# Fewer, larger and earlier GpSimd instructions around a quantised feed-forward stage

### What is the reference?

```python
# layer 3: _L0_ffn_ref, on the normalised rows
h = bit_linear(x, w1)                  # rows rounded to int8 levels, weights to -1, 0, 1
h = depthwise_conv1d(h.transpose(0, 2, 1), conv_w, conv_b)   # 3 taps, padding 1
h = silu(h.transpose(0, 2, 1))
x = x + bit_linear(h, w2)
# layer 4: _L1_xattn_ref
xn = layernorm(ctx, gm, bm); ln = layernorm(latents, gl, bl)
q = ln @ Wq
k, v = split(concatenate([xn, ln]) @ Wkv)
out = softmax(q k^T * 8) v
x = x + out @ Wout
```

### What does the change do?

`pre_conv` is zeroed as a whole by one memset of 128 x 1028 elements, in place of two memsets of the edge columns (2 elements each for a partition); its semaphore counts to 1 in place of 2. The memset of `scale_rows` loses its wait for `diag_ready` and moves from ahead of the split of the key/value weights to behind the row scales of stage 4 (`twice_scale`). The low part of the query weights is one instruction of 128 x 2048 in place of four of 128 x 512, and no longer waits for `hq_ready`; TensorE waits for a count of 1 in place of 4.

```diff
--- before.py
+++ after.py
@@ -552,7 +552,7 @@
         retire("dve", (w_shifted, 2 * W_CHUNKS), (xq_shifted, TT), (h_scaled, HB), (h_conv, 2 * HB), (hq_scaled, HB // HQ),
                (hq_ready, HB // HQ), (diag_ready, 2), (w_clipped, 2 * W_CHUNKS), (s3_x, TT))
         retire("pool", (s4_init, 6), (a4_lo, DT), (cT_rest, (KCHUNKS - 1) * KT),
-               (w_gained, DT), (wkv_high, DT), (wkv_low, DT), (wq_low, DT))
+               (w_gained, DT), (wkv_high, DT), (wkv_low, DT), (wq_low, 1))
         w5_loaded0, w5_loaded1, wo5_loaded = again("dma", "w5_0", "w5_1", "wo5")
         w5_loaded = [w5_loaded0, w5_loaded1]
         p5_mm, n5_sum, s5_sim, a5_T, o5_mm, s5_out = again("pe", "mm", "sum", "sim", "aT", "o", "out")
@@ -931,11 +931,8 @@
 
 
             ln_scales(2)
-            nc.gpsimd.memset(pre_conv[:, :, 0:1], 0.0).then_inc(edge_zero, 1)
-            nc.gpsimd.memset(pre_conv[:, :, T + 1:T + 2], 0.0).then_inc(edge_zero, 1)
-
-            pool.wait_ge(diag_ready, 1)
-            nc.gpsimd.memset(scale_rows[:].bitcast(F32), 0.0).then_inc(s4_init.sem, 1)
+            nc.gpsimd.memset(pre_conv[:], 0.0).then_inc(edge_zero, 1)
+
             pool.wait_ge(*w4_loaded[1](16))
             for dt in range(DT):
                 nc.gpsimd.tensor_copy(wkv_hi[:, dt], wkv_raw[:, dt]).then_inc(wkv_high.sem, 1)
@@ -946,9 +943,7 @@
             for dt in range(DT):
                 nc.gpsimd.tensor_scalar(wkv_raw[:, dt], wkv_raw[:, dt], g_ctx[:, dt:dt + 1], None, ALU.mult).then_inc(w_gained.sem, 1)
             pool.wait_ge(*w4_hi(1))
-            pool.wait_ge(hq_ready, HB // HQ)
-            for dt in range(DT):
-                nc.gpsimd.tensor_tensor(wq_lo[:, dt], wq_raw[:, dt], wq_hi[:, dt].bitcast(F32), ALU.subtract).then_inc(wq_low.sem, 1)
+            nc.gpsimd.tensor_tensor(wq_lo[:], wq_raw[:], wq_hi[:].bitcast(F32), ALU.subtract).then_inc(wq_low.sem, 1)
 
             def twice_scale(tt):
 
@@ -958,6 +953,7 @@
 
             for tt in range(TT):
                 twice_scale(tt)
+            nc.gpsimd.memset(scale_rows[:].bitcast(F32), 0.0).then_inc(s4_init.sem, 1)
 
             for dt in range(DT):
                 pool.wait_ge(*a4_hi(DT + dt + 1))
@@ -1696,7 +1692,7 @@
             dve.wait_ge(xq_T, DT)
             nc.vector.tensor_copy(xqT[:, 2:4], ps_b[:, 3, 0:2 * T].rearrange("p (d t) -> p d t", t=T)).then_inc(xqT_high, 1)
             dve.wait_ge(scale_ready, 1)
-            dve.wait_ge(edge_zero, 2)
+            dve.wait_ge(edge_zero, 1)
 
             def largest(g):
                 dve.wait_ge(h_size, g + 1)
@@ -2324,7 +2320,7 @@
                     done = nc.tensor.transpose(ps[:, 4 + dt, j * P:(j + 1) * P], xn[:, j, dt * P:(dt + 1) * P], ident[:])
                     if j == KT - 1:
                         done.then_inc(a4_T.sem, 1)
-            pe.wait_ge(*wq_low(DT))
+            pe.wait_ge(*wq_low(1))
             for hp in range(PAIRS):
                 if hp >= 2:
                     pe.wait_ge(*q_lo_ready(hp - 1))
```

### What does the profiler show before the change?

One profiled execution on the slowest core, in us unless ns is written; L12 is line 12 of the kernel. 1 busy time (PEld: TensorE's weight loads), 2 busy tenths in 40 slices (PEclk: granted clock), 3 DMA queues, 4 the chain that ended last, 5 costly groups with the idle time before them and its releaser, 6 DMA issues.

```text
span 2706.7 us, 33941 instructions
## 1 busy us (share of the span) xinstructions
PE 2509.7 (93%) x11618; PEld 1678.9 (62%) x11618; DVE 1829.3 (68%) x2003; ACT 1100.4 (41%) x1335; POOL 590.5 (22%) x414
## 2 busy tenths in 40 slices
PE   6999988967667899999999999999898899999998
PEld 5778876732233677777765555555476677777776
DVE  5878853189989677778886656666535666666665
ACT  2334422144436322222235555555332455555543
POOL 4555552078863311111110000000000000000000
PEclk9999999989977999999999999999899899999999
DMA  7667755710021134343233331333101366666663
GB/s 281 237 230 264 272 134 161 272 60 18 16 101 47 64 125 186 124 166 144 110 133 94 114 97 56 110 94 117 63 32 54 149 233 223 228 225 220 217 228 136
DMA packets 123659, 394.68 MB, mean 146 GB/s; under 512 B 23664, under 2 KB 39228, under 8 KB 97072
## 3 DMA queue, kind: packets, MB, share of 16 engines
q1 hardware_dynamic: 95584, 326.82, 34.2%
q10 hardware_dynamic: 27984, 66.66, 7.1%
HBM read 304.14 MB, written 89.30 MB: 145 GB/s over the span
## 4 chain that ended last, share of the span: by engine, by line
PE 79%; DVE 10%; DMA 4%; issue 3%; POOL 1%; ACT 1%; DVEq 0%; ACTq 0%; SPq 0%; POOLq 0%
PE ps L2126 18%; PE ps L2127 17%; PE ps L2128 17%; PE ps L2485 10%; PE ps L2495 9%; DVE ps L1643 4%; PE ps L2392 3%; DMA w_halves<-unit_lo 2%; PE ps L2746 1%; DVE drive L1643 1%; POOL drive L908 1%; DMA sh_raw<-in_s_parts 1%; DMA x_res<-in_x 1%; DVE ln_st L1489 1%; DVE read L1649 0%
## 5 line engine op out<-in xcount | busy, mean ns | idle before, releaser
L1879 DVE TENSOR_TENSOR sums<-sums,pT 128x1024 f32<-128x1024 f32 x272 | 319.2, 1222 | 194.0 <-ACT pT L1318 192.9
L1817 DVE SCALAR_TENSOR_TENSOR peak<-ps,rs_all,peak 128x1024 f32<-128x1024 f32 x272 | 335.6, 1278 | 93.8 <-PE ps L2392 93.6
L1318 ACT ACTIVATE pT<-ps,rs_all 128x1024 f32<-128x1024 f32 x272 | 284.9, 1112 | 230.6 <-PE ps L2485 230.4
L2495 PE MATMUL ps<-pT,values 128*64 128x512 f32 x1088 | 256.4, 602 | 0.0
L2231 PE MATMUL ps<-read,ident 128*128 128x512 f32 x256 | 146.1, 688 | 71.2 <-POOL read L921 37.5
L908 POOL TENSOR_TENSOR drive<-x_conv,bc_all 128x1024 f32<-128x1024 f32 x64 | 150.4, 2373 | 100.8 <-PE ps L2128 100.8
L972 POOL TENSOR_TENSOR cT_lo<-cT_raw,cT_hi 128x512 fp32r<-128x512 f32 x60 | 77.6, 1294 | 352.0 <-ACT cT_hi L1267 352.0
L2495 PEld LDWEIGHTS ps<-pT,values 128*64 128x64 f32 x1088 | 68.9, 136 | 132.7 <-issue 121.8
L2231 PEld LDWEIGHTS ps<-read,ident 128*128 128x128 f32 x256 | 46.6, 207 | 164.2 <-DVE read L1649 74.2
L2013 DVE TENSOR_TENSOR rgu_lo<-rgu_raw,rgu_hi 128x2048 fp32r<-128x2048 f32 x64 | 143.9, 2288 | 5.1 <-ACT rgu_hi L1401 5.1
L1180 ACT ACTIVATE ps<-delta,a_neg 128x512 f32<-128x512 f32 (+1 forms) x128 | 88.5, 692 | 126.8 <-DVE read L1649 113.3
(11 more groups left out here) (448 smaller groups left out, 6362.8 us busy)
## 6 DMA issues: line engine op xcount, KB each, us to landing
rgu_raw<-in_r_gate_up SPq DMA_DIRECT2D x64, 1024.0 KB, 4.8
rd_raw<-in_r_down SPq DMA_DIRECT2D x32, 1024.0 KB, 4.8
sh_raw<-in_s_parts SPq DMA_DIRECT2D x32, 768.0 KB, 4.3
key_rows<-key_hi SPq DMA_DIRECT2D x17, 1024.0 KB, 3.9
key_rows<-key_lo SPq DMA_DIRECT2D x17, 1024.0 KB, 5.9
value_rows<-values SPq DMA_DIRECT2D x17, 1024.0 KB, 8.9
ctxT_raw<-in_ctx_T SPq DMA_DIRECT2D x16, 1024.0 KB, 6.5
ctx_raw<-in_ctx SPq DMA_DIRECT2D x16, 1024.0 KB, 8.4
```

The lines of the kernel that those rows point to most:

```text
L1318: nc.scalar.activation(pT[:, i], ps[:, b:b + 2], ACT.Exp, scale=rs_all[:, bass.ds(c * KT + attend_tile(j, i)[1], 1)]).then_inc(s4_exp.sem, 1)
L1817: nc.vector.scalar_tensor_tensor(peak[:, p], ps[:, b:b + 2], rs_all[:, bass.ds(c * KT + kt, 1)], peak[:, p], ALU.mult, ALU.max).then_inc(s ...
L1879: nc.vector.tensor_tensor(sums[:, p], sums[:, p], pT[:, i], ALU.add).then_inc(s4_sum.sem, 1)
L2495: done = nc.tensor.matmul(ps[e * DK:(e + 1) * DK, 6 + p], values[:, s, kt, h * DK:(h + 1) * DK], pT[:, i, e], start=start and kt == 0, sto ...
```

### What were the times without the change?

| what | value |
|---|---|
| median of 3 executions | 2716.99 us |
| lowest, highest | 2708.42, 2723.14 us |
| profiled execution, its time | 2708.42 us |
| profiled execution, its span | 2706.7 us |
| PE / DVE / ACT / POOL busy in the span | 93% / 68% / 41% / 22% |
| TensorE's granted clock, mean | 0.966 of full speed |

### What was predicted before the run?

Around stages 3 and 4 a chain alternating between VectorE, TensorE and ScalarE was taken to set the end, with GpSimd mostly waiting. Gains of 0.6 + 0.45, about 1 us of 2717, gave 2716 us, range 2707 to 2724.

### Faster or slower?

The kernel now needs 0.60% more time.

| what | before | after |
|---|---|---|
| median | 2717.30 us | 2732.43 us |
| lowest, highest | 2708.42, 2724.82 us | 2730.96, 2742.05 us |
| span of the profiled execution | 2706.7 us | 2732.5 us |

The ratio is 1.0060, with an interval of 1.0040 to 1.0081: the change costs 15.1 us by the medians, 0.6%, outside the predicted range.

The account below looks back on a forecast made before the run.

Parts of the forecast that it names:

- Starting the splits of the key/value weights earlier: Stage 3: splits end some 6 us earlier, before many VectorE `col_max` additions, sparing one collision; 1.2 us gained, net 0.6.
- Up to 1 us may be given back: Stage 3: earlier splits may collide with VectorE's absolute maximum and rounding of `xn`, costing up to 1 us.
- removes 0.45 us of waiting: Start of stage 4: without its wait `wq_lo` runs at about 859 to 864 us; VectorE's 0.45 us idle before `xn` goes.
- The moved memset of `scale_rows`: Later fill of `scale_rows` on GpSimd: claimed to lie in an idle stretch of GpSimd; no term in the sum.
- One `wq_lo` instruction in place of four: Low part of the query weights on GpSimd: making it one instruction was claimed to save next to nothing.
- In the worst case some four collisions: Earlier splits and `wq_lo` collide with VectorE's chain steps, some four times at 1.2 us at most, giving 2722 us.

### Why was the prediction wrong?

The kernel became 15.1 us slower (ratio 1.0060, 1.0040 to 1.0081); a gain of about 1 us had been forecast. **Main cause:** without their waits, two groups of GpSimd instructions run under short VectorE steps on the critical chain (`tensor_scalar` with input and output in SBUF), and such a step stands still until the GpSimd instruction beside it ends. The two stretches concerned grew by 10.7 and 3.6 us (9.37 to 20.06, 5.02 to 8.59). With the first wait alone put back the first took 10.93 us, with the second alone the second took 5.01 us; with both waits put back, and all else as changed, the kernel took 2722.44 us against 2719.77 us of the kernel before, a ratio of 1.0008 (0.9998 to 1.0017).

Point by point:

1. *Starting the splits of the key/value weights earlier frees one step of `col_max` from a collision, a gain of 1.2 us.* Right: the `col_max` of 1.92 us is 0.68 us, and the loop is 1.50 us shorter.
2. *Up to 1 us may be given back in collisions with the absolute maximum and the rounding of `xn`.* This is the step that failed, a term of the sum mis-sized about tenfold. The absolute maximum, a reduction, lost nothing (2.29 us both times). But `xn` lost 0.60 us (0.55 to 1.15, under the enlarged memset of `pre_conv`), `t_max` 0.81, `t_scale` 0.56, the four rounding steps 5.79 (1.68 to 7.47) and `t_back` 2.09, together 9.85 us; TensorE's part behind them adds 0.85, with the granted clock at 0.50 of full speed to within 0.4 us of its end, where before the change it was 1.00 for the last 1.4 us. That is the 10.7 us of the first stretch. The collision had been priced as one event. It is a queue: GpSimd had eight instructions of 1.0 to 2.4 us back to back, and VectorE got one such step in between two of them. A chain of many short steps suffers most under a run of long instructions, since each waits for the end of the one beside it, whatever its own size.
3. *`wq_lo`, moved ahead by about 20 us, removes 0.45 us of waiting; the sum has no collision for it.* The 0.45 us did go, and from the first scaling of `hidden` to the last `xn` the time fell by 0.75 us (26.09 to 25.34). But at its new place it met `t_max`, four elements long, which took 3.74 us in place of 0.17. The second stretch grew by 3.57 us, eight times the gain. It had been ready to start at a moment when VectorE alone was on the chain; idle time of GpSimd was read as free time.
4. *The moved memset of `scale_rows` lies in an idle stretch of GpSimd.* True of GpSimd, and beside the point: VectorE's last `xn` ran under it and took 1.14 us in place of 0.55, so that from the scaling of `hidden` to the first `key_lo` only 0.16 us was gained.
5. *One `wq_lo` instruction in place of four saves next to nothing.* Right: 4.49 us of GpSimd in place of 4.96; and with four pieces at the new place the stretch was 8.14 us in place of 8.59.
6. *In the worst case some four collisions of 1.2 us each, 2722 us.* The mechanism was named, and both the price of one (up to 3.57 us) and their number were too low.

The profile before held the warning. Its GpSimd sat idle for 6.26 us while VectorE made the short steps from `xn` to the diagonals, and for 39.31 us that held the second such chain, from `t_max` to the diagonals. Only the one collision outside that idle time was there to be seen, and it was taken for the rule's full size, when it was what was left over with the waits in place.

The Trainium skill, page SBUF — State Buffer, section Who interferes with whom, says that VectorE and GpSimd share one pair of SBUF ports by an exclusive lock, that a `tensor_scalar`, copy or cast in a 2-port mode needs it, that a `tensor_reduce` never does, and that the loser is blocked for the whole instruction. Of ports and a lock no run here shows anything, but the times agree: `t_back` ended within 0.03 us of the end of the GpSimd instruction beside it, and the reduction stayed at 2.29 us. The page VectorE: DVE Perf Modes of the Trainium skill, section What auto-detection actually checks, ties the mode 2×_2P to a single source and a destination that are both in SBUF. That agrees too: with the output in PSUM the rounding took 2.71 us in place of 7.47.

What stays open: the part of TensorE behind the diagonals was 0.8 to 1.2 us longer in every variant than before the change, also where VectorE's steps were at their old length. The granted clock accounts for it (0.50 of full speed to within about half a microsecond of its end or beyond, products of 0.63 us in place of 0.38), but not why it rises later. And the medians differ by 15.1 us where the stretches account for 12.6; the interval allows it, and nothing was found that explains the rest.

### What carries over to other kernels?

Before moving GpSimd work into its idle time, look at what VectorE does there: many short `tensor_scalar` steps with both sides in SBUF on the critical chain make it an expensive place (10.7 and 3.6 us here), while the loop, most of whose steps have a side in PSUM, lost only 1.5 us to the same splits. A wait that holds GpSimd back may be what keeps the two engines apart, so test its removal in the stretch, step by step. In the timeline such a loss shows as longer steps of VectorE that end with a GpSimd row or up to 0.6 us behind it, and as no wait at all.

### What did the runs show of the hardware?

- The length of the blocked step doesn't matter: four elements for a partition waited 3.57 us (3.74 in place of 0.17).
- A memset of GpSimd blocks too, though it reads nothing: both `xn` under one took 1.15 and 1.14 us in place of 0.55.
- Not every VectorE step with both sides in SBUF is blocked: a reduction of 2048 elements for a partition took 2.29 us and a reciprocal of four 0.18 us, with and without a GpSimd split beside them.
- GpSimd's back-to-back instructions let one blocked VectorE step through between two of them; cut into four, `wq_lo` delayed its stretch by 3.12 us, whole by 3.57.
- Not every GpSimd instruction blocks a `tensor_tensor` of VectorE with both inputs in SBUF. Before the change one `col_max` that began under a `wkv_lo` took 1.92 us, but beside the scaling by `g_ctx`, 2.84 us an instruction, later ones stayed at 0.68 to 0.86 us:

```profile
827.84 11.34 POOL L947 TENSOR_SCALAR wkv_raw<-wkv_raw,g_ctx 128x1024 f32<-128x1024 f32 x4 [3.92 <-PE ps L2286]
```

```profile
829.07 0.68 DVE L1705 TENSOR_TENSOR col_max<-col_max,h_abs 128x512 f32<-128x512 f32 x1
...
837.14 0.86 DVE L1705 TENSOR_TENSOR col_max<-col_max,h_abs 128x512 f32<-128x512 f32 x1
```
